# The merged middle block of an eight-core network kernel: its steps in another order

## What was changed

Only the list `STEPS_middle` changes; no step that computes is added or dropped. The `dm` steps hold 46 matmuls before and 47 after, in 18 and 20 steps. Before the first R of layer a there are 3 before and 4 after, and after has one more behind its second R. Head group 1 now comes before head group 0 in stream 0 of both attentions. The four `r` that an `mx` needs are all there at these places of the layer's 16 `r`:

| | its four `mx`, in the order of the list |
|---|---|
| layer a before | 5th, 8th, 15th, 16th |
| layer a after | 6th, 10th, 13th, 16th |
| layer c before | 5th, 8th, 12th, 16th |
| layer c after | 4th, 8th, 13th, 16th |

Some banks differ. The diff, cut to the beginning of layer a and of layer c:

```diff
@@ -1806,34 +1806,34 @@
-STEPS_middle = """cen.a.0@7 kv.a@6 sq.a.0 var.a.0 xk.a cen.a.1@5 root.a.0 kvv.a k1.a kv.c@4 k2.a kr1.a
-    z.a.0 pre.t@6 xk.c sq.a.1 k3.a q.a.0@7 kr2.a kvv.c k1.c var.a.1 pc.t k2.c
-    tk.a.0@3 xq.a.0 root.a.1 h1.a.0 tk.a.1@7 k3.c sp.a.0 rp1.a.0 z.a.1 rp2.a.0 s5.a.0 q.a.1@6
-    ck.a.1 t1.a.0.0@5 xq.a.1 ck.a.0 t1.a.0.1@7 dm.3.0@2 h1.a.1 sp.a.1 c1.a.0.0 s5.a.1 c1.a.0.1 R.a.0.000@0
-    R.a.0.011@2 r.a.0.000 R.a.0.001@4 rp1.a.1 R.a.0.110@6 r.a.0.001 R.a.0.100@0 kr1.c r.a.0.100 R.a.0.010@4 rp2.a.1 kr2.c
-    r.a.0.010 t1.a.1.0@1 tk.c.0@0 c1.a.1.0 r.a.0.011 R.a.0.101@4 r.a.0.110 mx.a.0.0 ck.c.0 R.a.0.111@2 t1.a.1.1@1 r.a.0.101
-    tm.a.0.0@7 c1.a.1.1 tk.c.1@6 r.a.0.111 cm.a.0.0 R.a.1.100@0 mx.a.0.1 ck.c.1 R.a.1.110@2 r.a.1.100 U.a.0.01@4 S.a.0.0@6
-    E.a.0.01 r.a.1.110 U.a.0.00@0 F.a.0.0 tm.a.0.1@5 R.a.1.001@2 cm.a.0.1 R.a.1.011@6 r.a.1.001 E.a.0.00 U.a.0.10@4 r.a.1.011
...
-    rp2.c.0 x.t.1 t1.c.0.0@6 t1.c.0.1@7 c1.c.0.0 cen.c.1@5 c1.c.0.1 R.c.0.000@0 R.c.0.010@2 dm.1.10@4 r.c.0.000 sq.c.1
-    R.c.0.110@6 r.c.0.010 R.c.0.100@0 var.c.1 r.c.0.110 R.c.0.011@2 dm.1.11@4 root.c.1 r.c.0.011 R.c.0.001@6 dm.1.12@4 z.c.1
-    R.c.0.101@2 r.c.0.001 q.c.1@5 dm.1.13@4 xq.c.1 R.c.0.111@6 dm.1.14@4 mx.c.0.0 r.c.0.100 tm.c.0.0@5 dm.1.15@4 cm.c.0.0
-    h1.c.1 r.c.0.111 rp1.c.1 U.c.0.01@0 U.c.0.00@4 sp.c.1 E.c.0.01 S.c.0.0@6 dm.2.16@0 r.c.0.101 rp2.c.1 F.c.0.0
...
+STEPS_middle = """cen.a.0@7 kv.a@6 sq.a.0 var.a.0 xk.a kv.c@5 root.a.0 kvv.a k1.a k2.a cen.a.1@4 kr1.a
+    z.a.0 pre.t@6 xk.c k3.a sq.a.1 q.a.0@7 kvv.c kr2.a k1.c var.a.1 pc.t k2.c
+    tk.a.0@3 xq.a.0 root.a.1 h1.a.0 tk.a.1@7 dm.1.0@0 k3.c sp.a.0 ck.a.0 z.a.1 rp2.a.0 s5.a.0
+    q.a.1@6 dm.1.1@0 rp1.a.0 xq.a.1 ck.a.1 t1.a.0.1@5 h1.a.1 sp.a.1 t1.a.0.0@6 dm.2.2@2 c1.a.0.1 s5.a.1
+    rp2.a.1 R.a.0.111@0 R.a.0.100@2 c1.a.0.0 r.a.0.111 R.a.0.101@4 dm.1.3@7 r.a.0.101 R.a.0.110@0 rp1.a.1 R.a.0.000@6 r.a.0.110
+    R.a.0.011@4 kr2.c kr1.c r.a.0.011 t1.a.1.0@1 t1.a.1.1@0 c1.a.1.0 r.a.0.000 tk.c.1@5 r.a.0.100 c1.a.1.1 R.a.1.010@6
+    tk.c.0@4 r.a.1.010 mx.a.0.1 ck.c.1 R.a.0.010@0 ck.c.0 R.a.1.011@2 r.a.0.010 tm.a.0.1@7 R.a.0.001@4 cm.a.0.1 r.a.1.011
+    R.a.1.001@0 U.a.0.11@6 r.a.0.001 S.a.0.1@2 E.a.0.11 r.a.1.001 U.a.0.10@4 mx.a.0.0 F.a.0.1 R.a.1.100@6 R.a.1.101@0 r.a.1.100
+    E.a.0.10 R.a.1.000@2 r.a.1.000 tm.a.0.0@7 V.a.0.10@6 cm.a.0.0 r.a.1.101 mx.a.1.0 U.a.0.00@2 U.a.0.01@0 E.a.0.00 S.a.0.0@4
...
+    rp1.c.0 y.t.1@7 dm.1.13@2 s5.c.0 rp2.c.0 x.t.1 t1.c.0.1@6 t1.c.0.0@7 c1.c.0.1 cen.c.1@5 dm.1.14@2 sq.c.1
+    R.c.0.110@0 R.c.0.111@2 c1.c.0.0 r.c.0.110 var.c.1 r.c.0.111 R.c.0.100@0 root.c.1 R.c.0.010@6 r.c.0.100 R.c.0.101@2 dm.1.15@4
+    z.c.1 R.c.0.000@0 r.c.0.101 q.c.1@5 dm.1.16@4 r.c.0.000 R.c.0.011@2 dm.1.17@4 mx.c.0.1 xq.c.1 R.c.0.001@0 tm.c.0.1@4
+    r.c.0.011 cm.c.0.1 U.c.0.11@4 h1.c.1 r.c.0.001 rp1.c.1 S.c.0.1@2 sp.c.1 E.c.0.11 U.c.0.10@0 r.c.0.010 rp2.c.1
...
```

More of the change, by code:

```diff
@@ new lines @@
+STEPS_middle = """cen.a.0@7 kv.a@6 sq.a.0 var.a.0 xk.a kv.c@5 root.a.0 kvv.a k1.a k2.a cen.a.1@4 kr1.a
[7 more added lines that the diff above has]
+    E.a.0.10 R.a.1.000@2 r.a.1.000 tm.a.0.0@7 V.a.0.10@6 cm.a.0.0 r.a.1.101 mx.a.1.0 U.a.0.00@2 U.a.0.01@0 E.a.0.00 S.a.0.0@4
+    E.a.0.01 V.a.0.11 F.a.0.0 tm.a.1.0@7 v.a.0.1 R.a.1.111@0 R.a.1.110@2 cm.a.1.0 V.a.0.00@5 r.a.1.111 r.a.1.110 U.a.1.01@0
+    V.a.0.01 E.a.1.01 w.a.0.1 mx.a.1.1 S.a.1.0@2 v.a.0.0 m.a.0.1 tm.a.1.1@7 w.a.0.0 F.a.1.0 U.a.1.00@0 dm.1.4@4
+    m.a.0.0 cm.a.1.1 tn.a.0 E.a.1.00 U.a.1.10@2 o.a.0@7 U.a.1.11@4 E.a.1.10 x.a.0 S.a.1.1@0 E.a.1.11 cen.t.0@7
+    V.a.1.00@6 sq.t.0 F.a.1.1 var.t.0 V.a.1.10@5 root.t.0 V.a.1.01 z.t.0 gt.t.0@7 v.a.1.0 V.a.1.11 dm.7.5@2
+    th.t.0 w.a.1.0 m.a.1.0 v.a.1.1 w.a.1.1 m.a.1.1 tn.a.1 o.a.1@6 dm.2.6@2 g.t.0 og.t.0 x.a.1
+    lv.t.0 cen.t.1@7 dm.1.7@2 sq.t.1 var.t.1 dm.3.8@2 root.t.1 l7.t.0 l7p.t.0 tt.t.0@6 z.t.1 gt.t.1@7
+    ct.t.0 th.t.1 y.t.0@6 dm.2.9@2 x.t.0 cen.c.0@6 dm.4.10@2 sq.c.0 g.t.1 og.t.1 var.c.0 dm.7.11@2
+    lv.t.1 root.c.0 z.c.0 l7p.t.1 l7.t.1 q.c.0@7 tt.t.1@6 dm.2.12@2 xq.c.0 h1.c.0 ct.t.1 sp.c.0
+    rp1.c.0 y.t.1@7 dm.1.13@2 s5.c.0 rp2.c.0 x.t.1 t1.c.0.1@6 t1.c.0.0@7 c1.c.0.1 cen.c.1@5 dm.1.14@2 sq.c.1
+    R.c.0.110@0 R.c.0.111@2 c1.c.0.0 r.c.0.110 var.c.1 r.c.0.111 R.c.0.100@0 root.c.1 R.c.0.010@6 r.c.0.100 R.c.0.101@2 dm.1.15@4
+    z.c.1 R.c.0.000@0 r.c.0.101 q.c.1@5 dm.1.16@4 r.c.0.000 R.c.0.011@2 dm.1.17@4 mx.c.0.1 xq.c.1 R.c.0.001@0 tm.c.0.1@4
+    r.c.0.011 cm.c.0.1 U.c.0.11@4 h1.c.1 r.c.0.001 rp1.c.1 S.c.0.1@2 sp.c.1 E.c.0.11 U.c.0.10@0 r.c.0.010 rp2.c.1
+    F.c.0.1 s5.c.1 mx.c.0.0 t1.c.1.0@7 E.c.0.10 t1.c.1.1@6 tm.c.0.0@5 c1.c.1.0 V.c.0.10@4 c1.c.1.1 R.c.1.011@0 R.c.1.000@2
+    r.c.1.011 V.c.0.11 cm.c.0.0 r.c.1.000 R.c.1.110@0 U.c.0.01@6 r.c.1.110 R.c.1.010@2 E.c.0.01 r.c.1.010 R.c.1.001@0 dm.1.18@5
+    U.c.0.00@6 r.c.1.001 R.c.1.111@2 E.c.0.00 v.c.0.1 S.c.0.0@0 mx.c.1.0 r.c.1.111 R.c.1.100@4 F.c.0.0 R.c.1.101@6 r.c.1.100
+    tm.c.1.0@3 V.c.0.00@2 cm.c.1.0 r.c.1.101 U.c.1.01@0 w.c.0.1 mx.c.1.1 S.c.1.0@4 E.c.1.01 U.c.1.00@6 m.c.0.1 F.c.1.0
+    tm.c.1.1@3 V.c.0.01 cm.c.1.1 E.c.1.00 U.c.1.10@0 v.c.0.0 U.c.1.11@4 E.c.1.10 w.c.0.0 S.c.1.1@2 m.c.0.0 tn.c.0
+    E.c.1.11 V.c.1.00@7 o.c.0@6 F.c.1.1 V.c.1.01 x.c.0 V.c.1.10@6 v.c.1.0 w.c.1.0 V.c.1.11 dm.7.19@0 m.c.1.0
+    v.c.1.1 w.c.1.1 m.c.1.1 tn.c.1 o.c.1@7 x.c.1""".split()
```

## The program it belongs to

```python
x = x + _L1_xattn_ref(_layernorm(x, axis=-1), ctx_1024, ctx_1024, ...)
x = x + _L1_ffn_ref(_layernorm(x, axis=-1), L1_ffn_Wq, L1_ffn_routers, ...)
x = x + _L2_xattn_ref(_layernorm(x, axis=-1), ctx_1024, ctx_1024, ...)
...
scores = jnp.einsum('bhqd,bhkd->bhqk', Q, K) / np.sqrt(D_K).astype(np.float32)
attn = jax.nn.softmax(scores, axis=-1)
ctx = jnp.einsum('bhqk,bhkd->bhqd', attn, V)
...
gate = jax.nn.sigmoid(q_flat @ routers.T)          # 255 gates of a tree 8 deep
leaf_prob = _leaf_probs(gate)                      # products along 256 paths
ret = (leaf_prob @ leaf_values).reshape(Bv, Tv, d)
return jnp.einsum('btd,ed->bte', ret, Wout_w) + Wout_b
```

## Baseline

| | |
|---|---|
| time, median of 3 (lowest, highest) | 454.35 us (453.57, 457.37) |
| the profiled execution: its own time | 457.73 us |
| its span on the slowest core (the eight cores: 450.8 to 456.0) | 456.0 us |
| PE, PEld busy in the span | 84%, 44% |
| DVE, ACT, POOL busy in the span | 56%, 43%, 20% |
| middle block, from its first matmul (220.4 us) to about 310 us | 90 us |
| PE, DVE, ACT, POOL busy between 220 and 310 us | 82.1, 53.9, 53.7, 16.9 us |
| mean granted TensorE clock between 220 and 310 us | 0.92 |

### Its profile

One profiled execution on the slowest core, in us unless ns is written; L12 is line 12 of the kernel. 1 busy time (PEld: TensorE's weight loads), 2 busy tenths in 40 slices (PEclk: granted clock), 3 DMA queues, 4 the chain that ended last, 5 costly groups with the idle time before them and its releaser, 6 DMA issues. The chain is left out here.

```text
span 456.0 us, 7004 instructions; the slowest of 8 cores (450.8 to 456.0 us)
## 1 busy us (share of the span) xinstructions
PE 380.9 (84%) x2576; PEld 201.2 (44%) x2576; DVE 255.8 (56%) x673; ACT 193.9 (43%) x412; POOL 90.3 (20%) x109
## 2 busy tenths in 40 slices
PE   5998466898898979999789989898769988887863
PEld 2543226544433233444554445444446664554341
DVE  1419999194983222221676256742898664546934
ACT  1327451326277413020375765652467761433301
POOL 1009825100022303003311120121400000310540
PEclk9999857999999989999877999998999999899996
DMA  6998740000000000000100000000000000000000
GB/s 139 196 293 218 186 128 1 0 0 2 0 4 0 1 1 1 0 0 0 29 2 1 1 1 1 1 3 0 0 2 1 1 1 0 0 4 1 0 1 12
DMA packets 15546, 14.09 MB, mean 31 GB/s; under 512 B 7931, under 2 KB 13080, under 8 KB 15192
## 3 DMA queue, kind: packets, MB, share of 16 engines
q1 hardware_dynamic: 15224, 13.54, 11.3%
q10 hardware_dynamic: 288, 0.10, 0.1%
HBM read 13.50 MB, written 0.13 MB: 30 GB/s over the span
## 5 line engine op out<-in xcount | busy, mean ns | idle before, releaser
L133 PE MATMUL P<-identb 128*128 128x512 bf16 x314 | 82.4, 398 | 9.1 <-DVE L0x_sc L1146 7.1
L133 PEld LDWEIGHTS P<-identb 128*128 128x128 bf16 x314 | 30.9, 102 | 48.5 <-issue 19.0
L2247 DVE TENSOR_REDUCE mid_nm<-P 128x4 f32<-128x616 f32 x32 | 23.8, 788 | 10.1 <-PE P L2055 10.1
L714 DVE TENSOR_REDUCE L0f_nm<-P 128x2 f32<-128x768 f32 (+3 forms) x22 | 23.8, 1122 | 8.0 <-PE P L612 7.7
L1684 PE MATMUL P<-L0m_hm,L0m_w 128*128 128x512 f32 x64 | 28.0, 595 | 0.0
L886 POOL TENSOR_TENSOR L0x_prod<-L0x_qs,L0x_kg 128x1536 f32<-128x1536 f32 x6 | 20.6, 3460 | 28.3 <-ACT L0x_qs L1075 26.8
L668 ACT ACTIVATE L0f_prob<-P 128x512 f32<-128x512 f32 x40 | 20.7, 624 | 3.3 <-PE P L623 3.1
L561 POOL TENSOR_SCALAR_AFFINE_SELECT L0f_prob<-L0f_prob 128x512 f32<-128x512 f32 x16 | 9.9, 638 | 57.3 <-ACT L0f_prob L668 57.3
L1399 ACT ACTIVATE L2f_prob<-P,L2f_nm 128x512 f32<-128x512 f32 (+1 forms) x32 | 17.8, 593 | 7.8 <-DVE L2f_nm L1512 7.6
L1281 PE MATMUL P<-L2f_ks,L2f_qs 128*128 128x512 bf16 (+1 forms) x96 | 17.8, 327 | 3.4 <-DVE L2f_qs L1489 1.8
L889 DVE CUSTOM_DVE_ANT_0 L0x_prod<-P,L0x_kg 128x96 f32<-128x96 f32 x96 | 17.3, 252 | 4.2 <-ACT L0x_qs L1075 3.6
(11 more groups left out here) (523 smaller groups left out, 799.0 us busy)
## 6 DMA issues: line engine op xcount, KB each, us to landing
L0m_w<-in_L0m_w SPq DMA_DIRECT2D x1, 2048.0 KB, 13.7
L0m_w<-in_L0m_w SPq DMA_DIRECT2D x1, 1024.0 KB, 16.2
L2m_w<-in_L2m_w SPq DMA_DIRECT2D x1, 640.0 KB, 5.7
L0x_on<-in_L0x_woh SPq DMA_DIRECT2D x1, 512.0 KB, 7.5
L0f_va<-in_L0f_va SPq DMA_DIRECT2D x1, 512.0 KB, 5.7
L2m_w<-in_L2m_w SPq DMA_DIRECT2D x1, 320.0 KB, 6.9
mid_maxsel<-in_maxsel SPq DMA_DIRECT2D x1, 320.0 KB, 2.9
L0x_prod<-in_x SPq DMA_DIRECT2D x1, 256.0 KB, 3.8
```

What stands on the lines that cost most here:

```text
L133: nc.tensor.matmul(G["P"][:, bank, :].rearrange("p (n c) -> p n c", n=4), G["identb"][:], G["identb"][:].unsqueeze(1).to_broadcast([128, 4 ...
L714: nc.vector.tensor_reduce(S.nm[:, qt, first:first + 2 * many].rearrange("p (i e) -> p e i", e=2), P[:, bank:bank + 2, 0:many * width].rear ...
L2247: ops.tensor_reduce(nm[b][:, t, 8 * h + 4 * pg:8 * h + 4 * pg + 4].rearrange("p (i e) -> p e i", e=2), P[:, bank:bank + 2, 0:2 * LK].rearr ...
```

## Forecast, written ahead of the run

The prediction took TensorE's own work and the alternating chain of scores, maxima, second scores and exponential to bind the middle block. Maxima places -0.3 us and clock -0.9 us summed to -1.2 us, giving 453.1 us, range 449.0 to 458.0 us.

## Measured

Change in run time: -0.41%.

The changed kernel took 454.12 us in the median of 20 runs, against 455.72 us in 20 runs of the kernel before (453.57 to 458.93). The ratio is 0.9959, with a 95% interval of 0.9942 to 0.9976: 0.41% faster, or 1.9 us by this ratio; the two medians differ by 1.6 us. One run of the changed kernel at 464.96 us is left out of the ratio, since the cores of one die stood at 457.7 to 463.2 us there at a mean clock of 0.89 to 0.91. The kernel before had been measured at 454.35 us in its first three runs; in 20 it is 1.4 us longer, and its runs scatter for the reason that makes the gain.

What follows compares the result with a forecast made beforehand.

Steps and rivals of the forecast that it cites:

- no more than 1% either way: Whole kernel: time within 1% of before, chance 0.56, against 0.24 for faster and 0.20 for slower by over 1%.
- Clock term: First attention (layer a), middle block: unread matmuls in other gaps shorten the low-clock stretch; a quarter of 3.5 us, -0.9 us.
- Chain term: Second attention (layer c), middle block: maxima one reduction earlier, worth 0.8 us at most, most given back; -0.3 us.
- Later maxima in stream 0 of the first attention: Layer a, middle block: second group of maxima 2 reductions later, 1.6 us, starving ScalarE's exponentials; part of the slower case.
- The forecast's way to 459.5 us: Layer a, strongest slower case: starved exponentials 1.6 us plus low stretch longer by ten microseconds, 3.5 us; slower by over 1%: 0.20.
- TensorE as the engine that the others wait on least: Middle block: TensorE busy 7.7 of 9, 11.7 of 12 and 10.6 of 12 us, so its own work binds too.

## Afterwards

### Why the prediction was near, and where it missed

**The main cause.** The kernel became 1.9 us faster (ratio 0.9959) mainly because TensorE no longer falls to its low level, 1.2 GHz, for about 10 us in the first attention on some of the cores. In the profile of before two cores of eight had this stretch and were 3.0 us later for it; in the profile of after none. Putting only the first attention in the new order gave ratio 0.9957, putting only the tree and the second attention in the new order gave 0.9985 with an interval that holds 1, and leaving the old order as it was with two unread matmuls more in the first attention (matmuls whose result nobody reads) gave 0.9962. With the new order, but three unread matmuls in one batch instead of the five spread ones of the first attention, the low level was back on five cores of eight. So the unread matmuls hold the clock: with two of them added and no computing step moved, the stretch was gone from all eight cores. The new order has an effect of its own too, but a small one: 0.4 us over the block on cores without the low stretch.

**Forecast: no more than 1% either way, 453.1 us.** It came out at 454.12 us, inside the range and within 1%. The forecast gain was 1.2 us and the measured one 1.9 us by the ratio, 1.6 us between the medians. The middle of the forecast was 1.0 us low because it was counted from 454.35 us, the median of three runs of before, which 20 runs put at 455.72 us: a start 1.4 us too low and a gain 0.4 us too small partly make up for each other, and that is luck. Three runs can't place the median of a kernel whose slowest core is lengthened by up to 3 us in most runs and not in the rest.

**Clock term, forecast -0.9 us: a quarter of 3.5 us for a shorter low stretch.** The mechanism was right, with both sizes off. A low stretch costs 3.0 us (the first attention's first result is added to X at 254.46 against 251.50 us on two cores that begin together), not 3.5; my 3.5 took all the work of these ten microseconds as bound to TensorE. And the chance was too small: the stretch didn't get rarer by a quarter but vanished from the profile, and over the timed runs cores longer than 453.2 us fell from 19% to 1%. What I passed over is that the time is a maximum over eight cores. In 28 of 35 runs of the kernel before at least one of the eight cores was over 453.2 us. A stretch that each core has in one case of five or so is on the slowest core in most runs, so removing it is worth much of its full 3 us. The trace of before showed that cores 4 and 6 alone, at 456.0 and 454.2 us, stood over the rest at 450.8 to 453.0.

**Chain term, forecast -0.3 us, from the second attention's first group of maxima being complete one reduction earlier, most of it given back.** What was forecast for the whole, 0.3 us, is near the 0.4 us that the block is shorter in itself, but by luck, since most of the 0.4 us comes from the tree. In the second attention it was given back: the first stream of that layer ended 2.8 us earlier and the second, which ends the block, 0.2 us earlier beyond what the tree had gained (31.4 against 31.5 us for the layer). The forecast of one reduction, 0.79 us, for the first stream was far too small, since the forecast looked at the first maxima alone and not at all that the list drew forward behind them; on the end it makes no difference.

**The term that was missing: the tree, -0.35 us.** It takes 13.1 us from the last update of the first attention to its own last one, where it took 13.5. The wait for the first stream's last product is 2.15 us instead of 2.36, and of the new list's differences there the plain one is that an unread matmul which stood just ahead of that product (0.21 us of TensorE's time) now stands elsewhere. With the tree and the second attention alone in the new order the tree took 13.1 us too, and with the first attention alone in it 13.5 us; that the unread matmul is the reason was read from the traces and not run by itself. I had counted the unread matmuls in all, 46 and 47, and not looked where in the chain each stands.

**Later maxima in stream 0 of the first attention, forecast as a possible loss of 1.6 us.** Its first exponential starts 1.0 us later and its first update of X 1.3 us later (252.77 against 251.50), but the second stream makes it good: the layer ends 43.1 instead of 43.0 us after the block's start. The forecast's way to 459.5 us, by starved exponentials and a low stretch that grows by another ten microseconds, did not come: the low stretch went away instead of growing.

**TensorE as the engine that the others wait on least.** This was a misreading. TensorE is the busiest of them in the block (82.1 of 90 us), so it waits least itself, but the others do wait on it: VectorE stood idle for 10.1 us ahead of its row maxima before, all of it for TensorE's scores, and for 7.4 us after, 7.3 of it for the scores. The sum didn't use the statement.

### What to carry to other kernels

Before costing a change in a kernel that several cores run, compare the cores with one another in the trace of before: where two cores run the same instructions and one is 3 us longer, ask which stretch differs, and how often a core has it, because the slowest core sets the time. A list that reorders everything may owe its gain to one detail: try the detail on the old list. Here two unread matmuls, at most 0.1 us of the layer's time, gave ratio 0.9962, and a new order of 310 computing steps with its own unread matmuls 0.9959. Where an unread matmul has to stand to hold the clock was not separated here: of the two, one stood in a wait and one where the rows show none. One directly ahead of a product that the chain waits for seems to cost its own 0.21 us, as in the tree.

### What the runs showed of the hardware

**The clock can fall behind short waits, on some cores and not on others.** Ahead of the fall TensorE had waits of 0.35, 0.40 and 0.40 us between batches of matmuls of 0.3 to 0.7 us, none of them long. Cores 3 and 4 of the kernel before began the block together and had almost the same rows up to there; core 3 stayed at 1.00 and core 4 fell to 0.50 from 234.5 to 244.7 us, though TensorE was busy all through that stretch. The Trainium skill, in "TensorE: Matmul & The Clock Gate", section "A second HAM failure mode: psum-queue depth-cycling", tells of a kernel in which frequent micro-idles between groups of matmuls made the clock go back and forth between its two levels; the rows here agree with that, and show that it differs between cores as well. The same page, section "What's actually happening", says that the watching of TensorE's activity runs freely and doesn't start anew with the kernel. That would account for the difference between two cores with equal rows, but no run here shows it.

**It can also fall where no wait stands.** In the new order with three unread matmuls in one batch, core 2 falls at 228.4 us, ahead of the first R. Its timeline shows no wait of TensorE from 218.3 us to there, and in the last 6.7 us it was busy for 6.64 us at clock 1.00, in good part with small identity matmuls (16 of them took 2.29 us):

```profile
221.70:228.40 6.70, 6.64 (x47) 5.11 (x47) 5.50 (x20) 5.86 (x16) 4.27 (x8) 1.00 0.01 2
```

The changed kernel has two unread 128x512 matmuls in this place and no fall there on any core. So waits that the timeline shows are not the whole of what lowers the clock. What else counts is open.

**A low stretch can be given back later.** With the tree and the second attention alone in the new order, core 5 had the low stretch and ended the block 90.4 us after its start, and core 6, without it, 87.4 us. But from there to the end core 5 took 141.4 us and core 6 144.0 us. Core 5 of that kernel by stretch, then core 6, each from 1.6 to 1.7 us after the end of its block:

```profile
313.00:316.00 3.00, 2.96 (x17) 1.84 (x16) 0.00 (x0) 1.52 (x3) 0.90 (x2) 1.00 0.00 0
...
308.00:311.00 3.00, 3.00 (x7) 1.11 (x6) 0.00 (x0) 0.60 (x1) 1.00 (x2) 0.52 0.00 0
```

Core 6 is at the low level in the first microseconds of the next phase and core 5 isn't: the next layer norm's product is ready for VectorE 5.2 us after the block's end on core 5 and 6.6 us on core 6, which is 1.4 of the 2.6 us. The other 1.2 us come from the output at the very end, where core 6 is low again (clock 0.59 from 437.3 to 441.3 us) and core 5 is at 1.00 in the same work (440 to 445 us). So a low stretch can move or take away later ones. On cores 4 and 6 of the kernel before nothing was given back: after the block they took 144.7 us each, the others 143.7 to 144.6. In the new order without the early unread matmuls four of the five disturbed cores took 142.5 to 143.2 us for the rest, the undisturbed ones 143.7 to 144.8, so their loss of 1.1 to 1.9 us was in good part returned; the fifth lost 3.0 us and took 143.8. This, and the 0.4 us by which the new order is shorter in itself, go towards explaining why that kernel came out at 0.9978 and not at 1. A stretch's cost has to be followed to the end of the program. What sets which of the later falls comes is open.
